# A fused patch-embedding, retention and routed-expert kernel: a round of the top-k choice, two exponentials and part of a conversion change place

## The chip, the cores and the metric

The kernel runs on one core of one Trainium2 chip. The metric is the device time of one execution in microseconds, as the median of several runs. The engines are TensorE (PE in the rows; PEld is its weight load), VectorE (DVE), ScalarE (ACT) and GpSimd (POOL); SyncE (SP) issues most of the DMAs. Every engine has its own queue and works through it in order; engines wait for each other through semaphores.

## The reference

```python
h = tok(x); h = concatenate([h, txt], axis=1)           # 32 images, 196 patches + 128 text rows, width 256
h = h + retention(layernorm(h))                         # 8 heads, decay mask, gated output
h = h + ffn(layernorm(h))

def ffn(x, gate_w, w1, w2):                              # 8 experts, each takes its best 81 of 324 rows
    k = int(2.0 * t / e)
    probs = softmax(einsum('ntd,ed->nte', x, gate_w), axis=-1)
    g, m = top_k(probs.transpose(0, 2, 1), k)
    xin = x[batch_idx, m]
    hid = gelu(einsum('nekd,edf->nekf', xin, w1), approximate=False)
    out_tok = g[..., None] * einsum('nekf,efd->nekd', hid, w2)
    return zeros.at[batch_idx, m].add(out_tok)
```

## The kernel before

The 32 images form nine groups (0 to 8) of 2, 4, 4, 4, 4, 4, 4, 4 and 2 images. For each image there is an attention part in steps written `("attn", i, 0)` to `("attn", i, 12)` (embedding, turned rows, projections, gate, state, scores, retention, rows, output), two layer norms (`norm1`, `norm2`) and `post`, which adds the residual and makes the router's logits. When a group's images are through, its 8 experts' rows are chosen, and its experts are run: experts are numbered 8g to 8g+7, and in all there are 72. The experts of a group run among the attention steps of the next one, so that the last two groups' experts (56 to 63 and 64 to 71) run when no image is left.

The order is written out by `plan()`: one list of steps, of which each engine's block takes its own part, in the same order. What an engine does in a step is what its queue holds there.

**The choice.** `soft` (largest logit, difference; VectorE), `exp` (ScalarE), `prob` (sum, reciprocal, product; VectorE), `turnp` (TensorE turns the probabilities), then the copy `choose -1` and 11 rounds `choose 0` to `choose 10` of VectorE. A round finds the eight largest values of each row, their places, and strikes them out: MAX8, FIND_INDEX8, MATCH_REPLACE8 on a tile of 32 rows by 331 (L1374 to L1377). `topk` then writes the tile `pack` (L1386, L1387). In `index` TensorE turns `pack` (L871) and VectorE writes the row numbers `idx` (L1398), with which GpSimd gathers rows. Groups 1 to 7 are "calm": 7 of their rounds are spread over the first image behind them and the last four lie in the second image, three at "mask" (behind the scores' mask) and one after step 8. For a calm group, TensorE's `index` also waits until VectorE has scaled the retention rows (L1282) of that second image. Between `choose 9` and `choose 10` stand VectorE's sums of squares (L1276), an inverse root, and that scaling. The score masks are L1221; the state's two instructions ahead of them are L1254 and L1259.

**An expert.** `gather` (TensorE turns gathered rows, L885; VectorE copies them to `xin`, L1413), eight first products `mm1` of six matmuls each (L905), a gelu on ScalarE per product (L1046), `mm2` in four pieces of twelve matmuls (L927), a copy `yT` (L1063), `back` (TensorE turns it, L938; ScalarE weighs it into `y`, L1074; GpSimd adds it to the output by an indirect DMA, L1582). The hidden values are held as two float16 halves. For each pair of first products, a leading half is made by ScalarE (L1054, pairs 0 to 2) or VectorE (L1422, pair 3), and then VectorE makes the low half (L1426). VectorE's part of a pair is put off until the next `gather`, `mm1` or `mm2` step. A matmul of an expert has 324 columns in a group of four images (1 to 7) and 162 in a group of two (0 and 8). Two banks of PSUM serve the first products in turn, so `mm1` of index f waits for the gelu of f-2. In its queue ScalarE has, between the gelus of products 3 and 4, the leading half of pair 1 and the weighing of the expert before.

`with_exponentials` sets where `exp` and `prob` stand: for groups 2 to 7 the exponential is put off until product 1 of an expert has gone by; in group 7 none does before `turnp`, so that it stands just ahead of `turnp`. For groups 0, 1 and 8 it stands straight behind `soft`. The tables of Exp and Gelu differ, so that ScalarE loads a table ahead of the exponential and another one ahead of the next gelu.

## Time and profile before

| what | value |
|---|---|
| median of 3 runs | 1866.9 us (1864.12 to 1868.7) |
| the profiled execution's own time | 1862.49 us |
| its span, first to last instruction | 1860.7 us |
| TensorE busy | 1646.8 us, 89% |
| VectorE busy | 1318.9 us, 71% |
| ScalarE busy | 786.8 us, 42% |
| GpSimd busy | 759.2 us, 41% |
| mean granted TensorE clock | 0.964 of full speed |

The shares are averages: in the first quarter of the span TensorE's share is mostly 60 to 80% while VectorE is at 80% or more, and from there to the end TensorE is at 90% or more in nearly every slice. So a wait of TensorE behind about 430 us is time of the whole kernel, and only such waits are looked at below. The "idle before" of a row names in brackets the instruction that ended the wait.

### The profile page before, as it was taken

Reading aid. Unit: us, or ns where it says so; the run is one execution under the profiler, and the core shown is the slowest. Engines: PE = TensorE matmul, PEld = TensorE weight load, DVE = VectorE, ACT = ScalarE, POOL = GpSimd, SP = SyncE. Lnnn points to the kernel's source line nnn. Section 1 sums busy time; section 2 is a strip of 40 time slices with the busy share of each in tenths; the row PEclk is TensorE's granted clock in tenths of the full one; section 3 lists DMA queues with packets and bytes.
Section 4 is the critical chain, followed back from the end, with each engine's and each line's share of the span. In section 5 each row is a group of like instructions: output and inputs, shape, how many; then the busy total and the mean of one; then the engine's idle time right before and its main releaser. Section 6 shows DMA issues by size and latency. Waiting matters only on the chain. (4 is left out here: it accounts for less than half of the span.)

```text
span 1860.7 us, 38595 instructions
## 1 busy us (share of the span) xinstructions
PE 1646.8 (89%) x15178; PEld 1274.4 (68%) x15178; DVE 1318.9 (71%) x3507; ACT 786.8 (42%) x1486; POOL 759.2 (41%) x598
## 2 busy tenths in 40 slices
PE   3886767668999999999999999999999998889986
PEld 2553656557777777777777777677776776656676
DVE  4788888897688667976687768866887666654332
ACT  1220434334453444444443445444443444355454
POOL 0101323125442564336533654265434652275363
PEclk9998988789999999999999999999999999999999
DMA  9876588749876898788876988598778883466585
GB/s 133 165 173 133 86 201 194 145 139 180 174 174 155 174 195 175 155 163 190 170 160 124 193 182 155 140 187 185 171 165 158 188 179 88 120 171 171 155 242 141
DMA packets 215469, 304.64 MB, mean 164 GB/s; under 512 B 60642, under 2 KB 189882, under 8 KB 196858
## 3 DMA queue, kind: packets, MB, share of 16 engines
q1 hardware_dynamic: 139186, 123.86, 38.5%
q10 hardware_dynamic: 20552, 135.65, 21.9%
q0 software_dynamic: 55552, 42.68, 15.0%
q8 instruction: 120, 1.97, 0.4%
q14 instruction: 59, 0.48, 0.1%
HBM read 242.52 MB, written 59.41 MB: 162 GB/s over the span
## 5 line engine op out<-in xcount | busy, mean ns | idle before, releaser
L905 PE MATMUL pf<-xin,wr 128*128 128x324 f16 (+1 forms) x3456 | 485.5, 289 | 41.9 <-ACT h1f L1046 31.3
L1582 POOL DMA_INDIRECT out_dram<-y,slout x200 | 347.8, 1739 | 400.7 <-ACT y L1074 241.7
L927 PE MATMUL pf<-h,wr 128*128 128x324 f16 (+1 forms) x3456 | 454.2, 288 | 0.4 <-DVE h L1426 0.4
L905 PEld LDWEIGHTS pf<-xin,wr 128*128 128x128 f16 x3456 | 310.8, 98 | 173.8 <-ACT h1f L1046 40.0
L927 PEld LDWEIGHTS pf<-h,wr 128*128 128x128 f16 x3456 | 315.4, 98 | 108.3 <-issue 1.2
L1567 POOL DMA_INDIRECT xg<-x_split,idx x256 | 274.8, 1073 | 239.7 <-DVE idx L1398 152.8
L1046 ACT ACTIVATE h1f<-pf,wsc 128x324 f32<-128x324 f32 (+1 forms) x576 | 278.9, 497 | 198.0 <-PE pf L905 187.6
L1426 DVE SCALAR_TENSOR_TENSOR h<-h1f,wsc,h 128x648 f16<-128x648 f32 (+1 forms) x288 | 250.9, 882 | 157.4 <-ACT h L1054 154.6
L1063 ACT COPY yT<-pf 128x324 f32<-128x324 f32 (+1 forms) x144 | 57.1, 398 | 344.4 <-PE pf L927 344.4
L662 PE MATMUL pa<-we,xt 128*98 128x256 f32 x768 | 175.7, 386 | 0.0
L1054 ACT ACTIVATE h<-h1f,wsc 128x648 f16<-128x648 f32 (+1 forms) x216 | 167.4, 775 | 7.0
L662 PEld LDWEIGHTS pa<-we,xt 128*98 128x98 f32 x768 | 166.1, 245 | 2.1
L786 PE MATMUL pa<-w2g,oT 128*128 128x264 f32 (+2 forms) x512 | 98.9, 349 | 24.2 <-DVE oT L1291 24.2
L1074 ACT ACTIVATE y<-pf,gs 128x256 f32<-128x256 f32 (+1 forms) x200 | 79.1, 462 | 93.6 <-PE pf L938 93.6
L1537 POOL TENSOR_SCALAR s<-s,undo,gn 128x324 f32<-128x324 f32 x64 | 43.5, 761 | 177.5 <-DVE s L1248 169.9
L1221 DVE TENSOR_TENSOR sc<-pa,cst 98x784 f32<-98x784 f32 (+1 forms) x96 | 98.2, 1050 | 24.8 <-PE pa L746 24.2
L1276 DVE TENSOR_REDUCE ss<-sq 128x16 f32<-128x512 f32 x64 | 32.3, 545 | 106.8 <-ACT sq L1030 106.1
L1551 POOL TENSOR_TENSOR kt<-xh,cst 98x512 f32<-98x512 f32 x32 | 45.1, 1409 | 149.5 <-DVE xh L1147 135.4
L786 PEld LDWEIGHTS pa<-w2g,oT 128*128 128x128 f32 x512 | 79.1, 199 | 36.3 <-DVE oT L1291 29.1
L1012 ACT ACTIVATE xT<-pa 128x648 f16<-128x648 f32 x32 | 22.7, 710 | 172.7 <-PE pa L670 172.6
L1542 POOL TENSOR_TENSOR xhl<-xs,xhl 128x768 f16<-128x768 f32 x32 | 67.0, 2095 | 37.5 <-ACT xhl L1039 28.0
L746 PE MATMUL pa<-qT,kT 32*98 32x98 f32 (+1 forms) x1536 | 59.5, 290 | 22.2 <-DVE sbd L1254 18.5
(165 smaller groups left out, 2163.9 us busy)
## 6 DMA issues: line engine op xcount, KB each, us to landing
wr<-w_split ACTq DMA_DIRECT2D x128, 1024.0 KB, 7.3
xt<-in_x_dram SPq DMA_DIRECT2D x160, 196.0 KB
xt<-in_x_dram SPq DMA_DIRECT2D x96, 189.0 KB
w_split<-wr SPq DMA_DIRECT2D x16, 1024.0 KB, 5.3
raw<-in_L_ffn_w_dram SPq DMA_DIRECT2D x24, 512.0 KB, 9.1
xe<-in_x_dram SPq DMA_DIRECT2D x32, 196.0 KB
out_dram<-h SPq DMA_DIRECT2D x32, 196.0 KB
x_split<-xhl SPq DMA_DIRECT2D x32, 196.0 KB
```

Source lines behind the costliest of these rows:

```text
L662: last = pe.matmul(pa[0:HP, 0, D * c:D * (c + 1)], patches(xt, j, c), we[:, j, :], start=j == 0, stop=j == ES - 1)
L786: last = pe.matmul(pa[:, bank, o:o + d1 - d0], oT[:, hf, t0:t0 + P], w2g[:, hf, d0:d1], start=hf == 0, stop=hf == DH - 1)
L905: last = pe.matmul(pf[:, m % 2, 0:n], wr[:, e % 2, 0, wp, o:o + P], xin[:, e % 2, hf, xp, 0:n], start=k == 0, stop=k == 5)
L927: last = pe.matmul(pf[:, 2 + dh, 0:n], wr[:, e % 2, 1, wp, o:o + P], hidden(e)[:, hp, f, :], start=k == 0, stop=k == 3 * FO - 1)
L1046: act.activation(h1f[:, m // 2 % NH, m % 2, 0:n], pf[:, m % 2, 0:n], ACT.Gelu, scale=wsc[:, e % NE, 0:1])\
L1054: act.activation(hidden(e)[:, 0, f - 1:f + 1, :], h1f[:, m // 2 % NH, :, 0:n], ACT.Copy, scale=wsc[:, e % NE, 1:2]).then_inc(c_hh, 1)
L1074: act.activation(y[0:n, e % 2, c, :], pf[0:n, bank, o:o + D], ACT.Copy, scale=gs[0:n, group_of(e) % 2, e % NE, c:c + 1]).then_inc(c_y, 1)
L1221: return dve.tensor_tensor(dst, src, m, ALU.mult)
L1426: dve.scalar_tensor_tensor(hidden(e)[:, 1, f - 1:f + 1, :], pair, scale, hi, ALU.mult, ALU.subtract)\
L1542: pool.tensor_tensor(xhl[:, i % 2, :, 1, :], xs[:, :, :], xhl[:, i % 2, :, 0, :], ALU.subtract)\
L1567: pool.indirect_dma_start(out=xg[0:CAP, e % 2, s, :], out_offset=None, in_=scr_x[g % 3][0:SIZES[g] * S], in_offset=bass.IndirectOffsetOnAx ...
L1582: pool.indirect_dma_start(out=out_rows, out_offset=bass.IndirectOffsetOnAxis(ap=slout[0:n, g % 2, e % NE, c:c + 1], axis=0), in_=y[0:n, e ...
```

## The change

Three things, all in the tables and rules that make the order, and one more condition in the split of the hidden values.

1. Calm groups: round 7 of the choice moves from the mask of the second image to the place behind step 4 of that image (the state), and round 10 and `topk` move up to the mask. So VectorE's last four rounds stand as 1 and 3 where they stood as 3 and 1.
2. The exponential of group 7 moves up behind product 3 of expert 52, and its `prob` behind the next attention step. The softmax of the last group (8) moves behind product 3 of expert 56, its exponential behind product 1 of expert 57, and `turnp` follows later; the rounds of that last choice move by a few steps each.
3. For the experts of the last two groups, VectorE makes the leading halves of pairs 1 and 3, ScalarE those of pairs 0 and 2.

```diff
-DVE_PAIRS = (3,)
-ACT_PAIRS = FO // 2 - len(DVE_PAIRS)
+def on_vector(e):
+
+    return (1, 3) if group_of(e) >= NG - 2 else (3,)
+
+def vector_pairs(e):
+
+    return sum(len(on_vector(k)) for k in range(e))
...
-CALM = ({"mask": 3, 8: 1, 1: 1, 2: 1, "post": 1}, {"mask": 3, 8: ROUNDS})
+CALM = ({"mask": 3, 8: 1, 1: 1, 2: 1, "post": 1, 4: 1}, {"mask": ROUNDS})
...
-            put(0, ("soft", g))
+            put(GAP_ROUTE if g + 1 == NG else 0, ("soft", g))
...
-        if step[0] == "soft" and 2 <= step[1] < NG - 1:
+        if step[0] == "soft" and 2 <= step[1]:
             owed, ready = step[1], False
         elif step[0] == "soft":
             merged += [("exp", step[1]), ("prob", step[1])]
-        elif owed is not None and not ready and step[0] == "mm1" and step[2] == 1:
+        elif owed is not None and not ready and step[0] == "mm1" and step[2] == (3 if owed == NG - 2 else 1):
             merged.append(("exp", owed))
...
-                    if f % 2 and f // 2 not in DVE_PAIRS:
+                    if f % 2 and f // 2 not in on_vector(e):
...
-                    if k in DVE_PAIRS:
+                    if k in on_vector(e):
+                        if k != 3 and e >= 2:
+                            dve.wait_ge(m_2, DH * (e - 1))
                         dve.wait_ge(c_gelu, 2 * q + 2)
                         dve.tensor_scalar(hi, pair, scale, None, ALU.mult).then_inc(c_hd, 1)
-                        dve.wait_ge(c_hd, len(DVE_PAIRS) * e + DVE_PAIRS.index(k) + 1)
+                        dve.wait_ge(c_hd, vector_pairs(e) + on_vector(e).index(k) + 1)
```

The queue of VectorE in a calm group, from the last instruction of the second norm to the first score mask of the second image; names are tiles, `sbd` is the state, `h` the hidden values and `sc` the scores. Before:

```order
L1147 TENSOR_SCALAR xs<-h,mv,rs 128x256 x3
L1426 SCALAR_TENSOR_TENSOR h<-h1f,wsc,h 128x648
L1254 TENSOR_TENSOR sbd<-pa,cst 128x512
L1259 TENSOR_TENSOR sbd<-sbd 128x2x128
L1426 SCALAR_TENSOR_TENSOR h<-h1f,wsc,h 128x648
L1422 TENSOR_SCALAR h<-h1f,wsc 128x648
L1426 SCALAR_TENSOR_TENSOR h<-h1f,wsc,h 128x648
L1221 TENSOR_TENSOR sc<-pa,cst 98x4x2x98 x2
```

In the changed kernel:

```order
L1155 TENSOR_SCALAR xs<-h,mv,rs 128x256 x3
L1436 SCALAR_TENSOR_TENSOR h<-h1f,wsc,h 128x648
L1262 TENSOR_TENSOR sbd<-pa,cst 128x512
L1267 TENSOR_TENSOR sbd<-sbd 128x2x128
L1382 MAX top<-val 32x8
L1384 MAX_INDEX topi<-top,val 32x8
L1385 MATCH_REPLACE val<-top,val 32x331
L1436 SCALAR_TENSOR_TENSOR h<-h1f,wsc,h 128x648
L1432 TENSOR_SCALAR h<-h1f,wsc 128x648
L1436 SCALAR_TENSOR_TENSOR h<-h1f,wsc,h 128x648
L1229 TENSOR_TENSOR sc<-pa,cst 98x4x2x98 x2
```

One round (MAX, MAX_INDEX, MATCH_REPLACE) now stands between the state and the low halves of pair 2 and pair 3, and so ahead of the mask.

The queue of ScalarE round the exponential of group 7 (`lexp`), from a conversion to the copy `kT` behind the retention. Before, the exponential stands further down, behind `kT` and three copies of pixels:

```order
L1054 ACTIVATE h<-h1f,wsc 128x648
L1074 ACTIVATE y<-pf,gs 128x256 x2
L1074 ACTIVATE y<-pf,gs 68x256
L1046 ACTIVATE h1f<-pf,wsc 128x324 x2
L1054 ACTIVATE h<-h1f,wsc 128x648
L1046 ACTIVATE h1f<-pf,wsc 128x324 x2
L970 DMA wr<-w_split 128x4096
L1025 COPY kT<-pa 128x648
L1003 COPY xt<-xt 32x196x2
L1004 COPY xt<-xt 32x196x2
L1005 COPY xt<-xe 32x196x2
L1098 ACT_TABLE_LOAD
```

In the changed kernel:

```order
L1062 ACTIVATE h<-h1f,wsc 128x648
L1106 ACT_TABLE_LOAD
L1106 ACTIVATE lexp<-ldif 128x96
L1082 ACTIVATE y<-pf,gs 128x256 x2
L1082 ACTIVATE y<-pf,gs 68x256
L1054 ACT_TABLE_LOAD
L1054 ACTIVATE h1f<-pf,wsc 128x324 x2
L1062 ACTIVATE h<-h1f,wsc 128x648
L1054 ACTIVATE h1f<-pf,wsc 128x324 x2
L978 DMA wr<-w_split 128x4096
L1033 COPY kT<-pa 128x648
```

The exponential and its two table loads now stand ahead of and behind the weighing `y`, and so ahead of the gelus of products 4 and on.

The queue of VectorE round the softmax of the last group (`lmax`, `ldif`, `lsum`, `lrec`, `prob`); `xin` is written here for expert 56, whose first products wait for it. Before:

```order
L1147 TENSOR_SCALAR xs<-h,mv,rs 128x256 x3
L1426 SCALAR_TENSOR_TENSOR h<-h1f,wsc,h 128x648
L1341 TENSOR_REDUCE lmax<-lg 128x3x2
L1344 TENSOR_TENSOR ldif<-lg,lmax 128x24x2
L1351 TENSOR_REDUCE lsum<-lexp 128x3x2
L1354 RECIPROCAL lrec<-lsum 128x3x2
L1356 TENSOR_TENSOR prob<-lexp,lrec 128x3x16
L1422 TENSOR_SCALAR h<-h1f,wsc 128x648
L1426 SCALAR_TENSOR_TENSOR h<-h1f,wsc,h 128x648
L1413 COPY xin<-pf 128x648 x2
```

In the changed kernel:

```order
L1155 TENSOR_SCALAR xs<-h,mv,rs 128x256 x3
L1436 SCALAR_TENSOR_TENSOR h<-h1f,wsc,h 128x648
L1432 TENSOR_SCALAR h<-h1f,wsc 128x648
L1436 SCALAR_TENSOR_TENSOR h<-h1f,wsc,h 128x648
L1421 COPY xin<-pf 128x648 x2
L1436 SCALAR_TENSOR_TENSOR h<-h1f,wsc,h 128x648
L1421 COPY xin<-pf 128x648 x2
L1349 TENSOR_REDUCE lmax<-lg 128x3x2
L1352 TENSOR_TENSOR ldif<-lg,lmax 128x24x2
L1432 TENSOR_SCALAR h<-h1f,wsc 128x648
```

The softmax stood ahead of the last conversion of expert 55 and of both writes of `xin`; now its first two instructions stand behind four of them, and the other three further down.

In the last choice, `index` (and with it `choose 10` and `topk`) stood behind product 5 of expert 62 and stands behind product 6 now. As VectorE's part of a pair is put off to the next product, its queue held one low half of expert 62 (pair 1) ahead of that round, and now holds two (pairs 1 and 2).

## Rows read from the trace of the kernel before

**Rows 1.** Waits of TensorE, whole span: total us, times, longest.

```profile
PE pa L871 <- DVE pack L1387: 30.9, 9, 9.0
```

**Rows 2.** TensorE, 955 to 1010 us: start, us, instructions, idle before.

```profile
984.58 0.73 PE L746 MATMUL pa<-qT,kT 32*128 32x128 f32 x16
...
993.78 5.40 PE L662 MATMUL pa<-we,xt 128*98 128x256 f32 x24
...
1001.37 0.26 PE L871 MATMUL pa<-cst,pack 32*81 32x32 f32 x1 [2.20 <-DVE pack L1387]
```

**Rows 3.** VectorE in the same stretch, same columns.

```profile
979.20 0.45 DVE L1259 TENSOR_TENSOR sbd<-sbd 128x256 f32<-128x256 f32 x1
...
981.77 1.85 DVE L1221 TENSOR_TENSOR sc<-pa,cst 98x784 f32<-98x784 f32 x2
...
995.37 1.01 DVE L1276 TENSOR_REDUCE ss<-sq 128x16 f32<-128x512 f32 x2 [4.13 <-ACT sq L1030]
...
999.30 0.48 DVE L1374 MAX8 top<-val 32x8 f32<-32x331 f32 x1
...
1001.07 0.25 DVE L1387 TENSOR_SCALAR pack<-topi,cst 32x81 f32<-32x81 uint32 x1
```

**Rows 4.** Stretches of TensorE: us, busy (instructions), granted clock, DMA share, GB/s.

```profile
1200.50:1205.00 4.50, 4.50 (x23) 0.62 0.26 10
...
1550.60:1556.00 5.40, 5.32 (x32) 0.50 0.05 9
...
1639.90:1644.80 4.90, 4.81 (x30) 0.51 0.50 102
```

**Rows 5.** TensorE at that step of the first four-image group.

```profile
414.33 0.26 PE L871 MATMUL pa<-cst,pack 32*81 32x32 f32 x1 [2.57 <-DVE pack L1387]
```

**Rows 6.** TensorE round the exponential of group 7.

```profile
1540.20 3.58 PE L905 MATMUL pf<-xin,wr 128*128 128x324 f16 x24
...
1550.61 0.72 PE L857 MATMUL pa<-cst,prob 98*32 98x98 f32 x3 [4.70 <-DVE prob L1356]
```

**Rows 7.** ScalarE, 1541 to 1550 us.

```profile
1541.36 0.52 ACT L1046 ACTIVATE h1f<-pf,wsc 128x324 f32<-128x324 f32 x1
...
1548.07 1.28 ACT L1098 ACT_TABLE_LOAD   x1
...
1549.36 0.28 ACT L1098 ACTIVATE lexp<-ldif 128x96 f32<-128x96 f32 x1
```

**Rows 8.** VectorE, 1613 to 1615 us (one row).

```profile
1613.47 1.02 DVE L1282 TENSOR_TENSOR sq<-pa,rg 98x512 f32<-98x512 f32 x2
```

**Rows 9.** TensorE, 1615 to 1641 us.

```profile
1616.47 0.34 PE L871 MATMUL pa<-cst,pack 32*81 32x32 f32 x1 [6.22 <-DVE pack L1387]
...
1639.91 3.42 PE L905 MATMUL pf<-xin,wr 128*128 128x324 f16 x12 [4.37 <-DVE xin L1413]
```

**Rows 10.** VectorE round the last softmax.

```profile
1635.20 0.23 DVE L1341 TENSOR_REDUCE lmax<-lg 128x6 f32<-128x48 f32 x1
...
1637.56 0.55 DVE L1422 TENSOR_SCALAR h<-h1f,wsc 128x648 f16<-128x648 f32 x1
```

**Rows 11.** TensorE's waits, 1657 to 1861 us.

```profile
PE pf L905 <- ACT h1f L1046: 12.4, 21, 1.0
```

**Rows 12.** ScalarE in one expert of group 7 and of group 8.

```profile
1730.09 0.83 ACT L1054 ACTIVATE h<-h1f,wsc 128x648 f16<-128x648 f32 x1
...
1807.21 0.57 ACT L1054 ACTIVATE h<-h1f,wsc 128x324 f16<-128x324 f32 x1
```

**Rows 13.** TensorE, one expert of each, and the last index step.

```profile
1732.48 3.61 PE L905 MATMUL pf<-xin,wr 128*128 128x324 f16 x24 [0.68 <-ACT h1f L1046]
...
1749.85 0.25 PE L871 MATMUL pa<-cst,pack 16*81 16x16 f32 x1 [2.10 <-DVE pack L1387]
...
1808.83 1.01 PE L905 MATMUL pf<-xin,wr 128*128 128x162 f16 x12 [0.81 <-ACT h1f L1046]
```

**Rows 14.** VectorE, the low half of the third pair.

```profile
1733.74 0.90 DVE L1426 SCALAR_TENSOR_TENSOR h<-h1f,wsc,h 128x648 f16<-128x648 f32 x1 [1.89 <-ACT h L1054]
```

More of the change, by code:

```diff
@@ L1419, in split @@
                     scale = wsc[:, e % NE, 1:2]
-                    if k in DVE_PAIRS:
+                    if k in on_vector(e):
+                        if k != 3 and e >= 2:
+                            dve.wait_ge(m_2, DH * (e - 1))
                         dve.wait_ge(c_gelu, 2 * q + 2)
                         dve.tensor_scalar(hi, pair, scale, None, ALU.mult).then_inc(c_hd, 1)
-                        dve.wait_ge(c_hd, len(DVE_PAIRS) * e + DVE_PAIRS.index(k) + 1)
+                        dve.wait_ge(c_hd, vector_pairs(e) + on_vector(e).index(k) + 1)
                     else:
-                        dve.wait_ge(c_hh, ACT_PAIRS * e + k - sum(j < k for j in DVE_PAIRS) + 1)
+                        dve.wait_ge(c_hh, FO // 2 * e - vector_pairs(e) + k - sum(j < k for j in on_vector(e)) + 1)
                     dve.scalar_tensor_tensor(hidden(e)[:, 1, f - 1:f + 1, :], pair, scale, hi, ALU.mult, ALU.subtract)\
```

## The prediction

> **What bounds the kernel now.** The page comes first. TensorE is busy 89% of the span and from about 430 us on nearly always, so time is won or lost only where TensorE stands idle or runs at half clock. The next view is TensorE's waits. The step that turns the chosen places (`index`) waits for VectorE's tile `pack` nine times, 30.9 us in all [rows 1]. Then the timelines of TensorE and VectorE round one such wait, the exponential of group 7, the last softmax, and one expert of each of the last two groups. The reader is to see in each which instruction ends the wait, and what VectorE or ScalarE did just before.
>
> The granted clock is read with them. It is 1.00 for nearly all of the second half, and at half of that, 1.2 instead of 2.4 GHz, behind most of the longer waits. A stretch at half clock is paid again: 4.50 us at 0.62 lost (1 - 0.62) x 4.50 = 1.7 us, 5.40 us at 0.50 lost 2.7, and 4.90 us at 0.51 lost 2.4 [rows 4].
>
> **The change part by part.** The profiled execution took 1862.49 us, its span is 1860.7; the median of the runs shown is 1866.9. The sum is made of differences within the profiled execution and taken off both.
>
> *The round, groups 2 to 6.* These five show one picture, with waits of 2.19 to 2.20 us; group 4 stands for them. TensorE ends the embedding at 993.78 + 5.40 = 999.18 and waits 2.20 us for `pack` [rows 2]. VectorE had scaled its rows when it began round 10 at 999.30, and was done with `pack` at 1001.32 [rows 3]. With round 10 and `topk` ahead of that scaling, `index` waits for the scaling only, which both kernels demand: about 0.25 us. That gives 1.95 us. It holds only if VectorE isn't late at the scaling. Its queue had 4.13 us of idle time ahead of the sums of squares [rows 3]. Into it go round 7's delay (about 1.5 us: from round 10's start to the end of `pack` is 2.0, less the two small instructions) and about 0.4 for `pack`, and 2 us stay free. The bound where that fails is rival 1.
>
> Against it stands what round 7 delays at its new place, behind the state (ends 979.65) and ahead of the first score mask, which ran 981.77 to 983.62 [rows 3]. It would end at about 985.1. TensorE's last scores wait for it and began at 984.58 with no wait [rows 2]: a new wait of 0.55 us. The bounds are 0 and 1.5. Low halves that the round also delays are needed later, in the second half of `mm2`. Net 1.4 us a group, five times: **7.0**. The half clock at 1200.5 followed the wait in one of the five; with the wait gone I count its 1.7 too. Together **8.7**, bounds 0 and 11.5.
>
> *The round, group 1.* Here VectorE also splits weights and has no idle time ahead of the sums; the wait is 2.57 us [rows 5]. The same work stands ahead of the later of scaling and `pack`, so `index` comes at the same time. **0**, bounds -2 and +2 (the clock moves often here).
>
> *The round, group 7.* TensorE waits 6.22 us, to 1616.47 [rows 9]. VectorE's scaling ends at 1614.49 [rows 8]; 0.4 for `pack` ahead of it makes 1614.9. **1.6**. Round 7 falls into gaps of VectorE before it. The wait is still over 4 us, so I leave the half clock behind it as it is.
>
> *Exponential of group 7.* The wait of 4.70 us at 1550.61 [rows 6] goes. But on ScalarE two table loads and the exponential now stand ahead of the gelu of product 4, which began at 1541.36: 1.28 + 0.28 + 1.28 = 2.85 us later [rows 7], so it ends at 1544.7. TensorE wants that bank for product 6, halfway through the 24 matmuls from 1540.20, at 1541.9 [rows 6]: a new wait of 2.9. The probabilities are long ready when TensorE comes to turn them. **1.8**, bounds 0 and 4.7. Behind the old wait the half clock cost 2.7 [rows 4]; a wait of 2.9 is between those that were followed by it and those that were not, and I count nothing.
>
> The loads are a place to weigh a page. The rows have the load at 1548.07 and the exponential at 1549.36, so a load takes 1.28 us and nothing stands behind it [rows 7]. The Trainium skill (ScalarE: Activation LUTs, What ACT_TABLE_LOAD costs) puts a switch at about 2.66 us, the load and a drain of 1.38. By the page two switches and the exponential would be 5.6 us, the new wait 5.6 and this term -0.9, an estimate from the page's figure. I go by the rows; the page is a rival below.
>
> *Softmax and exponential of group 8.* VectorE began the softmax at 1635.20 and the conversion behind it at 1637.56 [rows 10]; that 2.36 us is on the way to `xin`, for which TensorE waited 4.37 to 1639.91 [rows 9]. It goes, and a wait of 2.0 stays. Behind the old one lay 4.90 us at 0.51 [rows 4]. Of the 2.2 us waits in groups 2 to 6 one in five was followed by half clock, so I count its 2.4 as saved. The exponential now lies in the pause ahead of ScalarE's copies `yT`, but the second table load stands behind them, right ahead of a gelu: between 0 and 1.28 us, I take 0.3, as most of it lies in ScalarE's slack. **4.4**, bounds 1.1 and 4.8.
>
> *Leading halves, last two groups.* From 1657 us TensorE waits 12.4 us for gelus, 21 times [rows 11]. The long ones are 0.68 us in group 7 and 0.81 in group 8 [rows 13], at product 6, and ahead of gelu 4 ScalarE had the leading half of pair 1 (0.83 and 0.57 us) [rows 12] and the weighing. Without it the weighing starts earlier, but not before TensorE has turned the tile, so the gain is a little less than the half: 0.62 of the 0.68 six times and 0.4 once in group 7, 0.47 in seven of group 8 (the last I leave out, as the span ends with a DMA). That is 4.1 + 3.3 = **7.4**, bounds 0 and 12.4. VectorE has the room: it idles 1.89 us even ahead of the low half of pair 2 [rows 14].
>
> *Last index.* It waited 2.10 us [rows 13]. Now round 10 stands behind the low half of pair 2 as well. In expert 61 that half starts 1.26 us after product 6 and takes 0.90 [rows 13, 14]; round and `pack` take 2.05 more, and TensorE is through with product 6 after 0.83. The wait becomes about 3.4 to 3.5: **-1.4**, bounds -3 and +1. The half clock behind it stays.
>
> **Sum:** 8.7 + 0 + 1.6 + 1.8 + 4.4 + 7.4 - 1.4 = 22.5. The profiled execution would be 1840.0 and the median 1866.9 - 22.5 = **1844.4 us**.
>
> **The rivals.**
> 1. *The round only shifts.* The delay ahead of the masks takes back what `index` gives, because VectorE's queue is full there; for it speaks that the slack at the last scores is only 1 us. Against it, the 4.13 us of idle time behind. Term 8.7 goes: 1853.1.
> 2. *The halves give nothing.* The low halves of pair 1 come late from VectorE, or TensorE waits for the gelu for its own latency. For it speaks that a gelu can't start before its product ends; against it, ScalarE runs without a gap there. Term 7.4 goes: 1851.8.
> 3. *The clock falls anyway* behind the wait of 2.0 (2.4 us) and behind the new 2.9 for longer (2.7): 1849.5.
> 4. *Slower.* VectorE has no slack behind the state: round 7's 1.5 us then shows in full at the last scores and again at the retention, 3.0 instead of 0.55, and the clock falls behind it each time (2.7). That is 5.15 us more in seven groups, 36 us: 1880.5. It decides from 28 / 7 = 4 us a group on. Against it, TensorE came to the last scores 0.96 us after their mask was done, and VectorE still had 4.13 us to idle [rows 2, 3].
> 5. *A drain behind each table load*, as long as the load (1.28 us [rows 7]): 2.6 more at the first exponential and 1.3 at the second, 1848.3. Against it, the exponential started right behind its load. The Trainium skill's page named above has such a drain.
> 6. *The clock stays up* where I left it down: 2.7 at the exponential and about 2 at each of the two last index steps, like the stretches of [rows 4]: 1837.7.
> 7. *Little comes of it*: 1 and 2 together with the last index at its lower bound, 1862.
>
> **How the numbers follow.** Forecast 0.54 (own range 1839 to 1849); rivals 0.16, 0.10, 0.07, 0.03, 0.03, 0.03 and 0.04 in their order. The range 1838 to 1856 leaves out rivals 4, 6 and 7 and the tails of the first three. A measurement of this kernel tells about 0.3% (5.6 us) from no change; faster than that are all but rivals 4 and 7: 0.93. Within it rival 7: 0.04. Slower: 0.03.
>
> **What would show it.** In the profile after: five waits of TensorE for `pack` below 0.4 us or gone, with waits of 0.4 to 0.8 at the last scores; at group 7 about 4.6; the wait for `prob` gone, and one of 2.5 to 3 for a gelu some 9 us before its old place; a wait for `xin` of 2.0 with the clock at 1.00; waits at product 6 below 0.2 in group 7 and near 0.35 in group 8; a wait of 3.4 at the last `index`. The prediction is wrong if the waits at the scores come near 1.5 us, if the clock falls in several groups, or if VectorE's low halves become what TensorE waits for.

## Result and the profile after

| | median us (runs) | lowest to highest |
|---|---|---|
| before | 1867.7 (10) | 1864.1 to 1871.3 |
| after | 1861.2 (10) | 1856.5 to 1862.7 |

The ratio of after to before is 0.996, with a 95% interval from 0.9949 to 0.9972. The change saves 6.5 us of the 22.5 that were forecast, and the time lies outside the range of 1838 to 1856. The profiled execution of after took 1856.54 us, with a span of 1854.6. It is the fastest of its ten, 4.6 us below their median.

In the kernel after, line numbers are 8 higher than before for TensorE, ScalarE and most of VectorE, and 10 higher for VectorE's halves (L1422 and L1426 are L1432 and L1436) and for GpSimd.

The waits of TensorE, whole span of after (total us, times, longest). The line for `pack` answers to [rows 1].

```profile
PE pa L879 <- DVE pack L1395: 12.3, 2, 9.0
PE pa L764 <- DVE sc L1229: 11.9, 10, 4.0
PE pa L754 <- DVE sc L1229: 11.2, 11, 1.8
PE pa L879 <- DVE sq L1290: 7.8, 7, 4.7
```

The waits for the masked scores in the kernel before (same columns):

```profile
PE pa L756 <- DVE sc L1221: 8.8, 7, 4.1
PE pa L746 <- DVE sc L1221: 3.5, 6, 0.9
```

The index step (L879) now waits 12.3 + 7.8 = 20.1 us instead of 30.9. But the last scores (L754) and the product with the retained state (L764) wait 23.1 us instead of 12.3. The sum is 43.2 us in both kernels: the waits were moved and none of their time was removed. That is what the reader should see first.

The same place of group 4 as in [rows 2], TensorE of after:

```profile
992.39 0.73 PE L754 MATMUL pa<-qT,kT 32*128 32x128 f32 x16 [1.76 <-DVE sc L1229]
...
1007.34 0.23 PE L879 MATMUL pa<-cst,pack 32*81 32x32 f32 x1 [0.36 <-DVE sq L1290]
```

The index step did as forecast, from 2.20 to 0.36 us. The new wait at the last scores is 1.76 us and not 0.55. VectorE shows why: this is its work after round 7, which ends at 987.1.

```profile
987.04 0.87 DVE L1436 SCALAR_TENSOR_TENSOR h<-h1f,wsc,h 128x648 f16<-128x648 f32 x1
987.84 0.54 DVE L1432 TENSOR_SCALAR h<-h1f,wsc 128x648 f16<-128x648 f32 x1
988.41 2.16 DVE L1436 SCALAR_TENSOR_TENSOR h<-h1f,wsc,h 128x648 f16<-128x648 f32 x1
990.50 1.84 DVE L1229 TENSOR_TENSOR sc<-pa,cst 98x784 f32<-98x784 f32 x2
```

GpSimd in the same stretch has its subtraction for the low rows of the next image:

```profile
988.00 1.88 POOL L1552 TENSOR_TENSOR xhl<-xs,xhl 128x768 f16<-128x768 f32 x1 [1.02 <-ACT xhl L1047]
```

The second low half took 2.16 us, the first 0.87. It ended 0.7 us after GpSimd's subtraction did (990.57 against 989.88), so it got little of its work done beside it. In the kernel before, the subtraction of this place ran beside the score masks, which read PSUM and kept their time:

```profile
982.02 1.65 POOL L1542 TENSOR_TENSOR xhl<-xs,xhl 128x768 f16<-128x768 f32 x1 [0.98 <-ACT xhl L1039]
```

Both engines' instructions read two operands in SBUF here.

Group 5 shows the same queue without the meeting. There the three indirect DMAs ahead of GpSimd's subtraction took 2.34, 2.10 and 2.17 us (1.62, 1.56 and 1.80 in group 4), and the subtraction fell behind the start of the masks. VectorE, GpSimd and TensorE of after:

```profile
1187.19 0.89 DVE L1436 SCALAR_TENSOR_TENSOR h<-h1f,wsc,h 128x648 f16<-128x648 f32 x1
```

```profile
1189.09 2.33 POOL L1552 TENSOR_TENSOR xhl<-xs,xhl 128x768 f16<-128x768 f32 x1
```

```profile
1189.90 0.73 PE L754 MATMUL pa<-qT,kT 32*128 32x128 f32 x16 [0.45 <-DVE sc L1229]
```

The low half of pair 3 takes 0.89 us, and the wait is 0.45, near the 0.55 that were forecast. In the other four of groups 2 to 6 the wait is 1.75 to 1.78.

The Trainium skill (SBUF — State Buffer, section "SBUF: two separate sides") has it that VectorE and GpSimd share a port pair as an exclusive lock, which a VectorE instruction with two SBUF inputs takes against a GpSimd one that reads SBUF, and that the loser fully blocks. The rows of group 4 agree, with 0.87 against 2.16 us. Either engine can be the one that is held. Two images ahead of the rows of group 4, GpSimd and then VectorE of after:

```profile
889.76 2.86 POOL L1552 TENSOR_TENSOR xhl<-xs,xhl 128x768 f16<-128x768 f32 x1
```

```profile
890.23 0.88 DVE L1436 SCALAR_TENSOR_TENSOR h<-h1f,wsc,h 128x648 f16<-128x648 f32 x1
```

Here the low half keeps its 0.88 us, and the subtraction takes 2.86. Which of the two is held can't be told from the recorded starts alone: here GpSimd's comes first and it is GpSimd that pays, and in the next rows VectorE's comes first, by 0.34 us, and VectorE pays.

An image later a low half is held again, in each of groups 2 to 6, and takes 1.46 to 3.38 us. In group 3, VectorE, GpSimd and TensorE of after:

```profile
841.68 3.38 DVE L1436 SCALAR_TENSOR_TENSOR h<-h1f,wsc,h 128x648 f16<-128x648 f32 x1 [1.88 <-ACT h L1062]
```

```profile
842.02 2.33 POOL L1552 TENSOR_TENSOR xhl<-xs,xhl 128x768 f16<-128x768 f32 x1
```

```profile
846.74 1.13 PE L764 MATMUL pa<-qT,sbd 128*128 128x98 f32 x8 [1.83 <-DVE sc L1229]
```

Behind that wait stands a new stretch at half clock (us, busy (instructions), granted clock, DMA share, GB/s; the second and third rows are behind the new wait for the gelu and behind the wait for `xin`, and answer to [rows 4]):

```profile
848.00:851.40 3.40, 3.40 (x54) 0.51 0.84 268
1551.10:1554.50 3.40, 3.40 (x23) 0.50 0.84 109
1639.90:1643.20 3.30, 3.22 (x20) 0.50 0.52 64
```

From 430 to 1550 us the kernel before has 5 low halves of over 1.7 us, the kernel after 12. One of the five stood in full view, and the record of VectorE begins 0.58 us before that of GpSimd's subtraction there. Before, VectorE, GpSimd and TensorE in group 2:

```profile
533.60 3.62 DVE L1426 SCALAR_TENSOR_TENSOR h<-h1f,wsc,h 128x648 f16<-128x648 f32 x1
```

```profile
534.18 2.34 POOL L1542 TENSOR_TENSOR xhl<-xs,xhl 128x768 f16<-128x768 f32 x1
```

```profile
539.04 0.73 PE L746 MATMUL pa<-qT,kT 32*128 32x128 f32 x16 [0.64 <-DVE sc L1221]
```

The tail did nearly what was forecast. TensorE of after, round the exponential of group 7 (answers to [rows 6]), `index` of group 7 and the wait for `xin` ([rows 9]), the last index step and product 6 in group 8 ([rows 13]):

```profile
1550.14 2.54 PE L913 MATMUL pf<-xin,wr 128*128 128x324 f16 x12 [2.94 <-ACT h1f L1054]
...
1618.30 0.31 PE L879 MATMUL pa<-cst,pack 32*81 32x32 f32 x1 [4.68 <-DVE sq L1290]
...
1639.44 0.91 PE L913 MATMUL pf<-xin,wr 128*128 128x324 f16 x4 [2.04 <-DVE xin L1421]
```

```profile
1748.71 0.24 PE L879 MATMUL pa<-cst,pack 16*81 16x16 f32 x1 [3.34 <-DVE pack L1395]
...
1786.84 1.01 PE L913 MATMUL pf<-xin,wr 128*128 128x162 f16 x12 [0.36 <-ACT h1f L1054]
```

The waits for gelus from 1655 us on (answers to [rows 11]: 12.4 us, 21 times):

```profile
PE pf L913 <- ACT h1f L1054: 5.0, 15, 0.7
```

ScalarE of after at the exponential (answers to [rows 7]). Two loads and the exponential stand ahead of the gelu, the weighing lies between them, and each load is followed by its function 0.01 us later:

```profile
1545.58 1.28 ACT L1106 ACT_TABLE_LOAD   x1
1546.87 0.28 ACT L1106 ACTIVATE lexp<-ldif 128x96 f32<-128x96 f32 x1
1547.06 1.18 ACT L1082 ACTIVATE y<-pf,gs 128x256 f32<-128x256 f32 x3
1548.26 1.28 ACT L1054 ACT_TABLE_LOAD   x1
1549.55 0.95 ACT L1054 ACTIVATE h1f<-pf,wsc 128x324 f32<-128x324 f32 x2
```

Where the time went by stage can be read from the starts of the same instruction, the index product of each group. The columns are groups 1 to 7 (1 is the first four-image group), the last group, and the end of the span. The numbers are us against the kernel before, which started these at 414.3, 605.3, 802.7, 1001.4, 1199.6, 1399.2, 1616.5, 1749.9 and ended at 1860.7. The other rows belong to the experiments below.

| kernel | 1 | 2 | 3 | 4 | 5 | 6 | 7 | 8 | end |
|---|---|---|---|---|---|---|---|---|---|
| after | +0.8 | +1.5 | +2.8 | +6.0 | +5.6 | +4.5 | +1.8 | -1.1 | -6.1 |
| round_only | +1.2 | +1.9 | +6.7 | +10.6 | +13.4 | +11.9 | +11.2 | +12.3 | +12.8 |
| low_rows_late | +1.1 | -1.3 | -2.6 | -5.1 | -7.2 | -10.5 | -13.2 | -16.2 | -21.2 |
| no_round_low_late | +3.6 | +3.7 | +5.2 | +4.0 | +3.7 | +1.6 | +1.3 | -1.1 | -5.3 |
| low_rows_thirds | -3.8 | -3.4 | -4.4 | -3.1 | -5.2 | -8.3 | -12.8 | -16.0 | -20.5 |

From group 1 to group 6, where the round was to give 8.7 us, the kernel after lost 3.7. From there to the end it gained 10.6, where 13.8 were forecast. The 0.8 at group 1 and the differences up to it are of the execution: round_only has 1.2 there and low_rows_thirds -3.8.

### The profile page after: what moved, and what is told of

Same layout as the page of the kernel before. It is cut to its first block and busy times, and to the rows that moved or that the text cites. A ratio compares the mean times of both kernels' runs of the same rounds, so it can differ in the third digit from the quotient of the medians.

```text
span 1854.6 us, 38610 instructions
## 1 busy us (share of the span) xinstructions
PE 1652.3 (89%) x15178; PEld 1277.1 (69%) x15178; DVE 1339.9 (72%) x3523; ACT 778.6 (42%) x1470; POOL 773.1 (42%) x598
## 3 DMA queue, kind: packets, MB, share of 16 engines
q10 hardware_dynamic: 20552, 135.65, 21.7%
## 5 line engine op out<-in xcount | busy, mean ns | idle before, releaser
L1592 POOL DMA_INDIRECT out_dram<-y,slout x200 | 354.0, 1770 | 365.9 <-ACT y L1082 261.0
L1436 DVE SCALAR_TENSOR_TENSOR h<-h1f,wsc,h 128x648 f16<-128x648 f32 (+1 forms) x288 | 264.8, 930 | 78.6 <-ACT h L1062 74.5
L1062 ACT ACTIVATE h<-h1f,wsc 128x648 f16<-128x648 f32 (+1 forms) x200 | 156.2, 781 | 6.5
L1432 DVE TENSOR_SCALAR h<-h1f,wsc 128x648 f16<-128x648 f32 (+1 forms) x88 | 45.9, 522 | 70.3 <-ACT h1f L1054 69.7
L754 PE MATMUL pa<-qT,kT 32*98 32x98 f32 (+1 forms) x1536 | 59.6, 290 | 29.9 <-DVE sbd L1262 18.7
```

Source lines behind the costliest of these rows:

```text
L754: last = pe.matmul(pa[0:n, r, o:o + n], kT[a, hf, t0:t0 + n], qT[a, hf, t0:t0 + n], start=True, stop=True)
L1062: act.activation(hidden(e)[:, 0, f - 1:f + 1, :], h1f[:, m // 2 % NH, :, 0:n], ACT.Copy, scale=wsc[:, e % NE, 1:2]).then_inc(c_hh, 1)
L1436: dve.scalar_tensor_tensor(hidden(e)[:, 1, f - 1:f + 1, :], pair, scale, hi, ALU.mult, ALU.subtract)\
L1592: pool.indirect_dma_start(out=out_rows, out_offset=bass.IndirectOffsetOnAxis(ap=slout[0:n, g % 2, e % NE, c:c + 1], axis=0), in_=y[0:n, e ...
```

## The experiments

Each was run beside the kernel before; the ratio is to it. There were three sets. The median of before was 1874.0 us beside round_only, no_round, low_rows_late and round_step5 (23 runs), 1867.4 beside before_low_late, no_round_low_late, index9_low_late and low_no_halves (19), and 1867.4 beside the other four (10); after was run in a set of its own (1867.7). So kernels of different sets are compared by their ratios, and each such difference is uncertain by 0.3 to 0.4% of the time. Where medians of different sets are subtracted below, that is said. Waits are sums from the view of TensorE's waits, in us: those of the index step (for `pack` and `sq`), those for masked scores (`sc`), and both together. The last column counts low halves of over 1.7 us from 430 to 1550.

| kernel | median us | ratio, 95% | index | scores | sum | long halves |
|---|---|---|---|---|---|---|
| before | | | 30.9 | 12.3 | 43.2 | 5 |
| after | 1861.2 | 0.996 (0.9949 to 0.9972) | 20.1 | 23.1 | 43.2 | 12 |
| round_only | 1870.7 | 0.9982 (0.9959 to 1.0005) | 18.9 | 26.8 | 45.7 | 13 |
| no_round | 1863.1 | 0.9937 (0.9912 to 0.9962) | 32.2 | 12.2 | 44.4 | 6 |
| round_step5 | 1847.7 | 0.9864 (0.9834 to 0.9894) | 20.2 | 17.1 | 37.3 | 7 |
| low_rows_late | 1839.8 | 0.9823 (0.9793 to 0.9853) | 21.7 | 11.6 | 33.3 | 0 |
| before_low_late | 1864.8 | 0.9989 (0.9967 to 1.0011) | 32.4 | 10.4 | 42.8 | 0 |
| no_round_low_late | 1857.1 | 0.9957 (0.9935 to 0.9979) | 33.6 | 11.0 | 44.6 | 0 |
| low_rows_thirds | 1843.9 | 0.9862 (0.9835 to 0.9888) | 19.9 | 15.0 | 34.9 | 2 |
| index9_low_late | 1824.0 | 0.9765 (0.9742 to 0.9788) | 13.6 | 11.0 | 24.6 | 0 |
| idx9_last | 1822.1 | 0.9759 (0.9732 to 0.9786) | 12.2 | 11.7 | 23.9 | 6 |
| index9_and_round | 1821.0 | 0.9747 (0.9721 to 0.9773) | 10.8 | 13.1 | 23.9 | 0 |

**The round alone, and all but the round.** round_only is the kernel before with the changed CALM table and nothing else; no_round is the kernel after with the old one.

```diff
-CALM = ({"mask": 3, 8: 1, 1: 1, 2: 1, "post": 1}, {"mask": 3, 8: ROUNDS})
+CALM = ({"mask": 3, 8: 1, 1: 1, 2: 1, "post": 1, 4: 1}, {"mask": ROUNDS})
```

> The kernel before with nothing but the round's move in the calm groups. Theory A (the move pays for itself twice: index gives 1.84 us in each of groups 2 to 6, and the last scores take 1.75 us, of which 1.25 are a VectorE instruction that is held up by GpSimd's subtraction and 0.5 the round itself): no gain, 0 to +4 us against before, and the low half of pair 3 behind round 7 again near 2.1 us instead of 0.9. Theory B (the move is good as predicted, and something in the last two groups lost the rest): -7 to -9 us.

> The changed kernel with the old table of rounds, so only the exponentials and the halves are new. Theory A: these give what was predicted for them, 1.8 + 4.4 + 6.5 - 1.3 = 11.4 us, so -10 to -13 us against before and 4 to 6 us faster than the changed kernel. Theory B: -3 us or less against before, slower than the changed kernel.

The round alone gives nothing that these runs can tell (the interval holds 1), and the rest of the change alone gives 0.6%, no less than the whole change. So the whole gain of the change is that of its tail. In round_only, the low half behind round 7 took 2.16 us in three of groups 2 to 6 and 2.64 in two, where I had expected near 2.1.

**GpSimd's subtraction later.** The kernel after, with the subtraction of image i held back, from the third group on, until VectorE has masked the scores of image i+1.

```diff
 elif p == 11:
     pool.wait_ge(c_hi, i + 1)
+    if i >= FIRST[2] and i + 1 < B:
+        pool.wait_ge(c_scB, i + 2)
     pool.tensor_tensor(xhl[:, i % 2, :, 1, :], xs[:, :, :], xhl[:, i % 2, :, 0, :], ALU.subtract)
```

> The changed kernel, but GpSimd's subtraction that makes the low halves of the normalised rows also waits until VectorE has masked the next image's scores, from group 2 on, so that it can't lie beside the low half of pair 3. Theory A: that instruction is back near 0.9 us, the wait of TensorE at the last scores falls from 1.75 to about 0.5 us in groups 2 to 6, and the kernel is about 5 us faster than the changed one (-10 to -13 against before), if the subtraction does not meet another VectorE instruction with both sources in SBUF at its new place. Rival (VectorE's queue is simply too long there by the round): the wait stays at 1.75 us and the time too.

It took 1839.8 us, by the medians of two sets 21 less than the kernel after (1.4% by the ratios), where I had expected about 5. The profiled executions, the slowest of this kernel and the fastest of after, are 15 us apart, and all of the 15 lie between the index products of groups 1 and 6 (table of starts). In group 4, GpSimd, VectorE and TensorE of this kernel:

```profile
984.19 1.64 POOL L1554 TENSOR_TENSOR xhl<-xs,xhl 128x768 f16<-128x768 f32 x1 [6.99 <-DVE sc L1229]
```

```profile
978.63 0.89 DVE L1436 SCALAR_TENSOR_TENSOR h<-h1f,wsc,h 128x648 f16<-128x648 f32 x1
979.44 1.85 DVE L1229 TENSOR_TENSOR sc<-pa,cst 98x784 f32<-98x784 f32 x2
```

```profile
981.35 0.73 PE L754 MATMUL pa<-qT,kT 32*128 32x128 f32 x16 [0.48 <-DVE sc L1229]
```

The half is 0.89 us again and the new wait 0.48, where the prediction had 0.55. From group 1 to group 6 the kernel gains 11.6 us against before; the forecast term was 8.7. The late subtraction has 2.0 of these without the round (no_round_low_late, +3.6 to +1.6), so some 9.6 are the round's.

**The same edit where the round wasn't moved.** before_low_late has it on the kernel before, no_round_low_late on the kernel after with the old CALM table.

> The kernel before (profiled span 1860.7 us) with one edit: GpSimd's subtraction for the low rows of image i waits, from the third group on, until VectorE has masked the scores of image i+1. Theory A: what the blocking costs depends on where the subtraction falls. In the kernel before it meets a low half only once in most groups (3.62 us at 533.6, with a wait of 0.64 us of TensorE behind it), so alone the edit gives 0 to 5 us. Rival B: GpSimd and VectorE cost each other the same wherever they meet, and the edit is worth as much here as in the changed kernel, 15 to 25 us.

> The changed kernel with the subtraction late (1839.8 us in the last runs) and the round back in its old place. It says what the round move is worth where VectorE isn't blocked. Theory A: the forecast of the prediction holds there, 8 to 12 us with the half clock, so this kernel takes 1848 to 1853. Rival B: the move never was worth more than the 2 us that the trace after shows, and all of the rest came from the subtraction: 1840 to 1843.

Alone the edit gives nothing that these runs can tell: theory A, and against rival B. Together with the round it gives 1.4% (0.9823 against 0.996). And the round is worth 1.3% with the edit (0.9823 against 0.9957, give or take 0.4%; 17 us by the medians of two sets, 15.9 by the profiled spans, and both more than the 12 at most that I had expected) and nothing without it. Neither pays alone.

**The subtraction in three.** The kernel after with the subtraction at its old time, as three instructions of a third each.

```diff
-pool.tensor_tensor(xhl[:, i % 2, :, 1, :], xs[:, :, :], xhl[:, i % 2, :, 0, :], ALU.subtract)\
-    .then_inc(c_lo, 1)
+for c in range(3):
+    last = pool.tensor_tensor(xhl[:, i % 2, c:c + 1, 1, :], xs[:, c:c + 1, :],
+                              xhl[:, i % 2, c:c + 1, 0, :], ALU.subtract)
+last.then_inc(c_lo, 1)
```

> The changed kernel with GpSimd's subtraction at its old time, but in three instructions of a third of the columns each instead of one. If VectorE is held only until the instruction of GpSimd that runs is through, its low half of 2.16 us falls to about 1.5 or less, the new waits at the last scores from 1.75 to about 1.1 us or less, and it takes 1846 to 1856 instead of 1861.2. Rival: the three follow each other without a gap for VectorE, or VectorE shares the port with all of them: 2.1 us or more for the low half, and no change in time.

GpSimd, VectorE and TensorE in group 2:

```profile
583.58 2.75 POOL L1553 TENSOR_TENSOR xhl<-xs,xhl 128x256 f16<-128x256 f32 x3 [1.05 <-ACT xhl L1047]
```

```profile
583.99 1.19 DVE L1436 SCALAR_TENSOR_TENSOR h<-h1f,wsc,h 128x648 f16<-128x648 f32 x1
```

```profile
587.00 0.73 PE L754 MATMUL pa<-qT,kT 32*128 32x128 f32 x16 [0.78 <-DVE sc L1229]
```

VectorE is held for part of one third only, and the half takes 1.19 us. So it is in groups 3 and 6 too. In group 4, where the thirds follow an indirect DMA of GpSimd without a gap, it takes 2.92 us, and the wait at the last scores is 2.51; so splitting helps in most places and not in all. GpSimd pays instead (2.75 us for the three, 1.65 to 1.88 for the one), and has the time. It is no wait and no other order, only the length of GpSimd's instruction, and it gives 1% over the kernel after (0.9862 against 0.996).

**The round elsewhere.** The kernel after, with round 7 behind step 5 of attention (behind the first two score masks) in place of step 4.

```diff
-CALM = ({"mask": 3, 8: 1, 1: 1, 2: 1, "post": 1, 4: 1}, {"mask": ROUNDS})
+CALM = ({"mask": 3, 8: 1, 1: 1, 2: 1, "post": 1}, {5: 1, "mask": ROUNDS})
...
-            put(GAP[p], ("attn", i, p))
+            put(GAP[p], ("attn", i, p), i, p)
```

> The changed kernel with round 7 one step further down, behind the first two score masks instead of ahead of them. TensorE needs the third mask only 1.9 us after it was done before, so a round of 1.5 us should fit: no wait at the last scores, none above 0.3 at the retention, index still at 0.36 us. Theory A: 1.75 us less in each of groups 2 to 6 than the changed kernel, 1850 to 1854 us. Rival (any earlier place of the round costs what index gives): within 2 us of the changed kernel.

The waits at the last scores fall from 11.2 to 2.3 us, those behind them grow from 11.9 to 14.8, with single ones of up to 2.28 where I had expected none above 0.3. Four long halves stay in the image after the round's. It takes 1847.7 us, somewhat less than the 1850 that I had expected at the least.

**The two parts of the tail, on the kernel with the subtraction late.** low_no_halves has one line changed, low_no_exps three.

```diff
-    return (1, 3) if group_of(e) >= NG - 2 else (3,)
+    return (3,)
```

```diff
-put(GAP_ROUTE if g + 1 == NG else 0, ("soft", g))
+put(0, ("soft", g))
...
-if step[0] == "soft" and 2 <= step[1]:
+if step[0] == "soft" and 2 <= step[1] < NG - 1:
...
-... and step[2] == (3 if owed == NG - 2 else 1):
+... and step[2] == 1:
```

> The changed kernel with the subtraction late, but with VectorE taking only the fourth leading half in all groups, as before. By the prediction's term the halves are worth 7.4 us less the 1.4 us that they add at the last index step, so it takes 1845 to 1847 against 1839.8. By the rival that they give nothing it takes 1839 to 1841.

> The changed kernel with the subtraction late (1839.8 us), but with the exponential of group 7 and the softmax of group 8 where they stood before. By the prediction's two terms, 1.8 and 4.4 us, it takes 1845 to 1847, with the wait of 4.7 us for the probabilities and that of 4.4 us for the expert input back. A second point: with the halves left out the wait at the last index step was 3.17 us, not 2.10 as in the kernel before, so what lengthened it is the new place of the softmax and not the halves; if so it is 2.1 to 2.2 us here. Rival: the new wait of 2.9 us for a gelu costs as much as the old ones, and it takes 1839 to 1842.

Without the halves 1847.8 us (ratio 0.9888), without the exponentials 1845.5 (0.9869, 0.9844 to 0.9895): by the medians of different sets the halves are worth 8.0 us and the exponentials 5.7, by the ratios 12 and 9, each give or take 7. The traces tell more. From the index product of group 7 to the end low_no_halves takes 244.0 us and low_rows_late 236.2, so the halves are worth 7.8 in the profiled executions. From the index product of group 6 to that of group 7 low_no_exps takes 216.3 and low_rows_late 214.5, so the exponential of group 7 is worth 1.8, with what its half clock costs. The profiled execution of low_no_exps is its slowest, 8.7 us above the median, and what it has behind that can't be used for the softmax. The last index step of low_no_halves and of low_no_exps:

```profile
1738.96 0.24 PE L879 MATMUL pa<-cst,pack 16*81 16x16 f32 x1 [3.17 <-DVE pack L1395]
```

```profile
1736.81 0.24 PE L879 MATMUL pa<-cst,pack 16*81 16x16 f32 x1 [1.83 <-DVE pack L1395]
```

I had expected 2.1 to 2.2 us for the second. So it is the new place of the softmax and not the halves that lengthens this wait: with it the last round stands behind one more low half, and six more matmuls of the experts ahead of the index product (366 between the last two, not 360).

**The index step moved instead of the round.** index9_low_late is the kernel after with the old CALM table and the late subtraction, the index step put directly ahead of step 9, and the last one 2.2 us later. idx9_last is the same without the late subtraction, and index9_and_round is index9_low_late with the round moved too. The two parts of the edit, the index step of groups 1 to 7 and the last one, were not run apart.

```diff
 if s == 1 and calm(g - 1):
-    put(0, ("index", g - 1))
-put(GAP[9], ("attn", i, 9))
+    put(GAP[9], ("index", g - 1))
+    put(0, ("attn", i, 9))
+else:
+    put(GAP[9], ("attn", i, 9))
...
-put(0, ("index", g))
+put(2.2, ("index", g))
```

> The changed kernel with the subtraction late, the round in its old place, and the index step moved instead: in the four-image groups directly ahead of step 9 of attention, after the time that stood ahead of that step, and for the last group 2.2 us later. If an index wait is only a matter of what stands ahead of the product on TensorE, the waits on pack (2.2 in each of five groups, 2.57, 4.8 and 3.34 us) fall to under 1 us each, no new wait comes at the last scores, and it takes 1832 to 1838. Rival: step 9 waits no less for its own input, and the gather that follows the index comes later, so that the transposes of the next group's first expert wait for it: 1840 to 1848.

> The fastest kernel so far (1824.0 us) with GpSimd's subtraction back at its old time: the round in its old place, index ahead of step 9. It says whether moving the index needs the subtraction out of the way as moving the round did. In the old place of the round VectorE has room behind the state, and the edit was worth 6 us on the changed kernel without the round move (1863.1 against 1857.1, in different runs). By that it takes 1828 to 1834. Rival: the subtraction blocks VectorE here at a place where TensorE waits, as in the changed kernel, and it takes 1840 or more.

> The fastest kernel so far (1824.0 us) with the round at its new place too. With index ahead of step 9 nothing waits for pack any more in groups 2 to 6, so the round has nothing left to give there: only group 7's wait of 2.1 us at index can fall, to about 0.5, and the waits at the last scores come back at 0.1 to 0.5 us each. It takes 1822 to 1828. Rival: the two add up, and it takes 1810 to 1818.

All three are within 0.2% of each other, and 2.4% faster than before: the fastest kernels of this study, and faster than I had expected. Group 4 of idx9_last, TensorE, then VectorE and GpSimd:

```profile
976.94 0.73 PE L756 MATMUL pa<-qT,kT 32*128 32x128 f32 x16
...
995.65 0.26 PE L881 MATMUL pa<-cst,pack 32*81 32x32 f32 x1
...
998.39 1.84 PE L796 MATMUL pa<-w2g,oT 128*128 128x264 f32 x10
```

```profile
974.09 1.85 DVE L1231 TENSOR_TENSOR sc<-pa,cst 98x784 f32<-98x784 f32 x2
975.85 2.88 DVE L1438 SCALAR_TENSOR_TENSOR h<-h1f,wsc,h 128x648 f16<-128x648 f32 x1
...
995.65 1.66 DVE L1438 SCALAR_TENSOR_TENSOR h<-h1f,wsc,h 128x648 f16<-128x648 f32 x2
997.23 0.18 DVE L1408 CAST idx<-pa 81x32 uint32<-81x32 f32 x1
```

```profile
975.68 2.35 POOL L1554 TENSOR_TENSOR xhl<-xs,xhl 128x768 f16<-128x768 f32 x1
```

None of the three products waits. VectorE is blocked here too (2.88 us), but behind the masks of the scores and not ahead of them, and TensorE doesn't wait for it. This is why idx9_last doesn't need the late subtraction. The conversion to `idx` shows the second half of the gain. In the kernel with the late subtraction VectorE idled ahead of it, and the low halves and `oT` were queued behind:

```profile
1001.52 0.19 DVE L1406 CAST idx<-pa 81x32 uint32<-81x32 f32 x1 [3.31 <-issue]
1001.63 1.68 DVE L1436 SCALAR_TENSOR_TENSOR h<-h1f,wsc,h 128x648 f16<-128x648 f32 x2
```

```profile
1004.30 2.96 PE L794 MATMUL pa<-w2g,oT 128*128 128x264 f32 x16 [1.21 <-DVE oT L1299]
```

With the index step beside step 9 the halves stand ahead of the conversion, and the wait of 1.21 us for `oT` goes as well.

## Why the prediction was wrong

**The round, groups 2 to 6 (8.7 us): the step that failed.** The five waits at `index` fell as forecast, from 2.2 to 0.36 us. What failed is "a new wait of 0.55 us", in which round 7 delays the masks by its own length only. All durations of VectorE were carried over from before, and the low halves that the round also delays were set aside as needed later only. But the delay moves the low half of pair 3 under GpSimd's subtraction, which blocks it: 2.16 us for 0.89. The new wait is 1.75 to 1.78 in four of the five groups, outside the bounds of 0 and 1.5, and 0.45 in group 5, where the two don't meet. A second low half, blocked one image later, makes another wait at the product with the state (L764) in groups 2, 3 and 4, of 1.03, 1.83 and 0.43 us, with the half clock behind that of 1.83. In place of +8.7 the stretch gave -3.7 (table of starts). In it TensorE's idle time rose from 36.8 to 37.6 us and its busy time from 948.0 to 950.9. A stretch at half clock 6 us behind the index product of group 1, which the kernel before hasn't, is some 1.7 of the latter; the rest isn't explained.

That the block is the cause is shown from three sides. In group 5 of the same trace the low half isn't held, and the wait is as forecast. With the subtraction later the waits are 0.45 to 0.51 us, and the round gives 9.6 us for the 8.7. With the subtraction in thirds they are 0.78 to 0.81 in three groups, and the kernel gains 4.5 us from group 1 to group 6 where the kernel after lost 3.7.

The rivals of the prediction name this outcome only from outside. Rival 1 had the term gone because VectorE's queue is full; the queue isn't full (2.98 us of idle time ahead of the sums of squares in after, 4.13 before), and its 1853.1 is still 8 us too low. Rival 4 had waits at the scores and again behind them, which came, but it put them at 3.0 us together in each of seven groups, with half clock every time, and the kernel at 1880.5. The prediction's last part named the sign by which it would be wrong (waits of near 1.5 us at the scores, and VectorE's low halves as what TensorE waits for), but no cause for it.

**The round, group 1 (0).** The wait fell from 2.57 to 1.33 us, but the product itself began 0.8 us later than before, and 1.2 later in round_only. That is no gain, and within the bounds. **Group 7 (1.6).** From 6.22 to 4.68: 1.54, right.

**Exponential of group 7 (1.8).** Right in its rows: the wait of 4.70 gone, the new one 2.94 for 2.9. Nothing stands behind either load (function 0.01 us after its end), so rival 5 falls. The Trainium skill (ScalarE: Activation LUTs, section "What ACT_TABLE_LOAD costs") has a drain of 1.38 us in each switch of tables. These rows have none, and the measurement decides. Half clock lasted 3.4 us behind the new wait and 5.4 behind the old, so that 1.0 us was saved where nothing was counted. From the index product of group 6 to that of group 7 the kernel after gained 2.7 us, where this term and group 7's make 3.4.

**Softmax and exponential of group 8 (4.4).** The wait fell to 2.04 as forecast, a gain of 2.3. But the half clock, whose 2.4 us were counted as saved, stayed: 3.3 us long and not 4.9, so that it still cost 1.7 and 0.7 was saved. Here rival 3 was right for the most part.

**Leading halves (7.4).** Right: waits for gelus from 12.4 to 5.0, and 7.8 us by the trace without them.

**Last index (-1.4).** 3.34 us for 3.4 to 3.5, a loss of 1.2 and nearly right in size. It is due to the softmax's new place.

For the stretch from the index product of group 7 to the end, these measured parts make 2.3 (wait) + 0.7 (clock) + 7.4 - 1.2 = 9.2 us, and the kernel after gained 7.9 there. Where the other 1.3 us are isn't settled.

**What stays open.** With the subtraction out of the way, the round was worth 17 us by the medians of two sets, 25 by the ratios (give or take 7), and 15.9 by the profiled spans. Of the 15.9, the waits explain 11 (the sums 44.6 and 33.3). Between 430 and 1530 us, no_round_low_late has three stretches at half clock and low_rows_late has none; at 1.7 us each that is 5 more. Two of the three stand behind waits of 2.2 us at the index step, and the third, at 441.8, behind other waits, so the last 1.7 us may be chance. Of the five waits of 2.2 us one was followed by half clock in before and two in no_round_low_late. That shorter waits and a steadier clock go together is what the runs show; one was not tried without the other.

## What to carry to other kernels

When a step is moved on one engine, what slides with it changes its neighbours on the other engines. Before you carry a duration over, look in GpSimd's timeline at what will run beside the instruction at its new time, and in the profile for the same form of instruction with a second, longer duration: 0.89 and 3.62 us for one form was in the trace before. Of two engines that meet at a wait, try to move the consumer (here one index product, next to a product that waits anyway) before you move the producer. Where an edit gives nothing, try it once more with the suspected obstacle gone; here two edits that were worth nothing alone were worth over 1% together (0.9937 with neither, 0.9823 with both).

## What the runs showed of the hardware

- A low half on VectorE (two SBUF operands, 128x648) takes 0.89 us alone. Where it is held by a GpSimd subtraction on SBUF (128x768, 1.65 us alone) it takes 1.46 to 3.62 us and ends 0.7 us after it. Elsewhere it is the subtraction that is long, 2.86 us beside a low half of 0.88. Score masks with a PSUM operand kept their 1.84 to 1.85 us.
- The subtraction's records of 2.33 to 2.36 us are no sign of the block: one of 2.33 in before, at 647.83, has no VectorE instruction beside it. It begins before the end of the indirect DMA ahead of it (646.69 + 1.78 = 648.47).
- The block goes by instruction: beside three GpSimd instructions of a third each the same half takes 1.19 us in three groups, and 2.92 in one.
- A table load on ScalarE takes 1.28 us, and its function starts 0.01 us later.
- TensorE's granted clock stayed at 1.00 from 430 to 1530 us in low_rows_late, whose longest wait there at the scores and at `index` was 0.51 us. From 450 to 1530 us, half clock (3.4 us each time) followed one of the five waits of 2.2 us in before, one of five of 1.75 to 1.83 in after, three of seven of 1.75 to 2.42 in round_only, and two of five of 2.2 in no_round_low_late.
